# Finishing the last output tile in quarters, and two changes of order in the middle of a fused two-layer kernel

### Which function is being tuned?

```python
def layernorm(x): return (x - mean(x)) / sqrt(var(x) + 1e-5)

x  = L0_attn_data                                   # (2, 8192, 4096) f32
w1 = attn_weight * block_mask                       # 4096 x 4096, a 32x32 block is kept if its mask sum is > 0
x1 = x  + layernorm(layernorm(x) @ w1.T)            # layer 1
w2 = sign(ffn_weight)                               # 4096 x 4096
out = x1 + layernorm(layernorm(x1) @ w2.T + bias)   # layer 2
```

### Which lines change?

Three edits. (1) Of the last tile, seq 15, columns go in quarters of 1024: ScalarE scales and VectorE adds quarters 0, 1 and 2, GpSimd scales and adds quarter 3, and SP's queue stores all four, in the order 0, 3, 1, 2. (2) In units 12 to 15 GpSimd issues `store_x1` between the two halves of the next tile's x loads instead of behind them. (3) In units 15 to 22 ScalarE makes only the first six of the next unit's blocks of signs; blocks 6 and 7 are made at the beginning of the unit that uses them. `normalise` in units 12 to 15 comes after the block steps 2 and 5 instead of 3 and 6.

```diff
+        def last_part(q):
+            return slice(q * 1024, (q + 1) * 1024), f_o(30 + q // 2)[:, (q % 2) * 1024:(q % 2 + 1) * 1024]
...
 @blk.sync
+            for q in (0, 3, 1, 2):
+                if q == 3:
+                    s.wait_ge(sem["fog"], 1)
+                else:
+                    s.wait_ge(sem["fo"], 30 + q + 1)
+                cols, room = last_part(q)
+                s.dma_start(out_d[15 * 128:16 * 128, cols], room).then_inc(sem["stE"], 16)
+            s.wait_ge(sem["stE"], 64)
...
 @blk.vector
-                for h in range(2):
-                    add_residual(8 + i, h)
+                if i < 7:
+                    for h in range(2):
+                        add_residual(8 + i, h)
+            v.wait_ge(sem["ldG3"], 64)
+            for q in range(3):
+                cols, room = last_part(q)
+                v.wait_ge(sem["yt"], 30 + q + 1)
+                v.tensor_tensor(room, room, f_x(15)[:, cols], op=OP.add).then_inc(sem["fo"], 1)
...
 @blk.scalar
+                signs = [unit_block0(u) + b for b in (6, 7) if 16 <= u < 24]
+                signs += [unit_block0(u + 1) + b for b in range(6) if 15 <= u < 23]
                 for b in range(8):
-                    if 15 <= u < 23:
-                        n = unit_block0(u + 1) + b
-                        wait_ring_slot(a, n)
-                        sign_piece(n, 0)
-                        sign_piece(n, 1)
-                    if 12 <= u < 16 and b in (3, 6):
-                        normalise(2 * (u - 12) + (b == 6))
+                    if b < len(signs):
+                        wait_ring_slot(a, signs[b])
+                        sign_piece(signs[b], 0)
+                        sign_piece(signs[b], 1)
+                    if 12 <= u < 16 and b in (2, 5):
+                        normalise(2 * (u - 12) + (b == 5))
...
-            for i in range(8):
+            for i in range(7):
                 scale_y(8 + i, 0)
                 scale_y(8 + i, 1)
+            a.wait_ge(sem["ystat"], 16)
+            for q in range(3):
+                cols, room = last_part(q)
+                if q % 2 == 0:
+                    a.wait_ge(sem["stO%d" % ((30 + q // 2) % 3)], 160)
+                a.activation(room, f_y(15)[:, cols], AF.Identity, bias=NM[:, 15:16], scale=RS[:, 15:16]
+                             ).then_inc(sem["yt"], 1)
...
 @blk.gpsimd
                 if 12 <= u < 16:
                     ta = 2 * (u - 12)
-                    for q in range(4):
-                        load_xp(ta + 1, q)
+                    load_xp(ta + 1, 0)
+                    load_xp(ta + 1, 1)
                     store_x1(ta)
+                    load_xp(ta + 1, 2)
+                    load_xp(ta + 1, 3)
                     if u < 15:
                         load_y1(ta + 2)
-                        for q in range(4):
-                            load_xp(ta + 2, q)
+                        load_xp(ta + 2, 0)
+                        load_xp(ta + 2, 1)
                     store_x1(ta + 1)
                     if u < 15:
+                        load_xp(ta + 2, 2)
+                        load_xp(ta + 2, 3)
                         load_y1(ta + 3)
...
-            for i in range(8):
+            for i in range(7):
                 store_out(8 + i)
...
+            cols, room = last_part(3)
+            g.wait_ge(sem["ldG3"], 64)
+            g.wait_ge(sem["stO1"], 160)
+            g.wait_ge(sem["ystat"], 16)
+            edge(g.tensor_scalar(room, f_y(15)[:, cols], RS[:, 15:16], NM[:, 15:16], OP.mult, OP.add))
+            g.tensor_tensor(room, room, f_x(15)[:, cols], op=OP.add).then_inc(sem["fog"], 1)
```

More of the change, by code:

```diff
@@ L159 @@
          "tr", "tev", "mm", "blk", "ev1", "ev2", "bns", "self", "xp", "x1stat", "x1norm",
-         "ystat", "yt", "fo", "pool"]
-        + ["ldS%d" % i for i in range(STAGES)] + ["ldP%d" % i for i in range(STAGES)]
+         "ystat", "yt", "fo", "pool", "fog", "stE"]
+        + ["ldS%d" % i for i in range(STAGES)] + ["ldP%d" % i for i in (0, 1, 5, 6)]
         + ["ldX%d" % i for i in range(16)] + ["ldH%d" % i for i in range(16)] + ["ldR%d" % i for i in range(NRING)]
@@ L1046, in _ @@
                     load_residual(12 + i)
+            cols, room = last_part(3)
[4 more added lines that the diff above has]
+            g.tensor_tensor(room, room, f_x(15)[:, cols], op=OP.add).then_inc(sem["fog"], 1)
             for k in range(3):
-                g.wait_ge(sem["stO%d" % k], 16 * len(range(k, 32, 3)))
+                g.wait_ge(sem["stO%d" % k], 16 * len(range(k, 30, 3)))
     return nc
```

### What did one profiled run look like?

One profiled execution on the slowest core, in us unless ns is written; L12 is line 12 of the kernel. 1 busy time (PEld: TensorE's weight loads), 2 busy tenths in 40 slices (PEclk: granted clock), 3 DMA queues, 4 the chain that ended last, 5 costly groups with the idle time before them and its releaser, 6 DMA issues.

```text
span 1922.0 us, 25603 instructions; the slowest of 8 cores (1913.1 to 1922.0 us)
## 1 busy us (share of the span) xinstructions
PE 1848.6 (96%) x9216; PEld 872.2 (45%) x9216; DVE 976.0 (51%) x1452; ACT 484.0 (25%) x449; POOL 218.1 (11%) x417
## 2 busy tenths in 40 slices
PE   3889999999999999999989999999999999999996
PEld 2445444444444444444444444444444444444442
DVE  6885777965644421666523454443452333332465
ACT  5437000000000000233463434443410100110032
POOL 4234000000111110111000000000001001000110
PEclk9899999999999999999999999999999999999998
DMA  9994999978998753887689988889845456562383
GB/s 312 324 336 156 303 314 322 320 273 263 290 314 241 249 166 107 287 263 221 223 270 315 281 281 267 272 285 310 275 159 181 163 205 213 181 203 72 141 297 159
DMA packets 121693, 471.49 MB, mean 245 GB/s; under 512 B 13520, under 2 KB 13520, under 8 KB 106208
## 3 DMA queue, kind: packets, MB, share of 16 engines
q1 hardware_dynamic: 85248, 289.44, 47.7%
q0 software_dynamic: 36320, 180.40, 26.7%
HBM read 354.45 MB, written 115.34 MB: 244 GB/s over the span
## 4 chain that ended last, share of the span: by engine, by line
PE 89%; DMA 6%; SPq 2%; ACT 1%; DVE 1%; issue 1%; DVEq 0%; ACTq 0%; POOL 0%; POOLq 0%
PE pb L466 87%; PE pb L453 2%; DMA ST<-w2s 2%; DMA YS<-w1s 2%; DMA ST<-mask 1%; SPq L385 1%; ACT HT L785 1%; SPq L355 1%; DVE RING L629 0%; ACT RING L801 0%; SPq L360 0%; ACT HT L832 0%; DVEq L187 0%; DVE MR L608 0%; ACT ST L824 0%
## 5 line engine op out<-in xcount | busy, mean ns | idle before, releaser
L466 PE MATMUL pb<-RING,HT 128*128 128x512 bf16 (+1 forms) x8192 | 1778.0, 380 | 7.1 <-DVE RING L629 4.4
L466 PEld LDWEIGHTS pb<-RING,HT 128*128 128x128 bf16 x8192 | 801.2, 98 | 971.3 <-issue 15.2
L717 DVE TENSOR_TENSOR YS<-pb,BIA 128x512 bf16<-128x512 f32 x112 | 77.3, 692 | 351.0 <-PE pb L466 350.8
L654 DVE BATCH_NORM_STATS2 BNST<-YS 128x6 f32<-128x512 bf16 x240 | 151.8, 683 | 173.0 <-ACT YS L795 172.7
L795 ACT ACTIVATE YS<-pb 128x512 bf16<-128x512 f32 x128 | 74.9, 599 | 576.1 <-PE pb L466 575.5
L629 DVE TENSOR_TENSOR RING<-ST,ME 128x1024 bf16<-128x1024 f32 x122 | 146.1, 1223 | 110.3 <-PE pb L466 71.2
L801 ACT ACTIVATE RING<-ST 128x1024 fp8e4<-128x1024 f32 x128 | 132.1, 1069 | 174.2 <-DMA ST<-w2s 169.5
L608 DVE TENSOR_REDUCE MR<-ST 128x1 f32<-128x1024 int32 x123 | 147.2, 1215 | 40.4 <-DMA ST<-mask 38.8
L824 ACT ACTIVATE ST<-HT,NM,RS 128x2048 f32<-128x2048 bf16 x32 | 65.5, 2090 | 382.6 <-DVE NM L601 380.8
L785 ACT ACTIVATE HT<-pb 128x1024 bf16<-128x1024 bf16 x128 | 120.9, 1043 | 114.8 <-PE pb L453 114.8
L700 DVE TENSOR_TENSOR HT<-HT,ST 128x1024 bf16<-128x1024 bf16 x64 | 75.6, 1223 | 84.7 <-DMA ST<-x 81.9
(11 more groups left out here) (46 smaller groups left out, 317.7 us busy)
## 6 DMA issues: line engine op xcount, KB each, us to landing
ST<-w2s SPq DMA_DIRECT2D x128, 512.0 KB, 12.6
ST<-mask SPq DMA_DIRECT2D x123, 512.0 KB, 9.8
ST<-w1s SPq DMA_DIRECT2D x122, 512.0 KB, 11.2
ST<-x POOLq DMA_DIRECT2D x64, 512.0 KB, 11.1
out<-ST POOLq DMA_DIRECT2D x32, 1024.0 KB, 6.4
HT<-x SPq DMA_DIRECT2D x26, 1024.0 KB, 25.0
y1d<-YS POOLq DMA_DIRECT2D x32, 512.0 KB, 6.2
c1d<-RING POOLq DMA_DIRECT2D x32, 512.0 KB, 9.8
```

The lines of the kernel that those rows point to most:

```text
L466: ins = t.matmul(bank(b), HT[:, c:c + 128], w[:, e * 512:(e + 1) * 512], start=(first and e == 0), stop=(last and e == 3))
L654: v.bn_stats(BNST[:, c:c + 6], YS[:, i * 512:(i + 1) * 512]).then_inc(sem["bns"], 1)
L717: v.tensor_tensor(YS[:, i * 512:(i + 1) * 512], bank(i), BIA[:, (slab % 2) * 512:(slab % 2) * 512 + 512], op=OP.add).then_inc(sem["ev2"], 1)
```

### How fast was the old version?

| | |
|---|---|
| median of 3 executions | 1925.12 us (1923.22 to 2000.25) |
| profiled execution, its own time | 1924.08 us |
| its span on the slowest core (core 6) | 1922.0 us |
| spans of the eight cores | 1913.1 to 1922.0 us |
| TensorE matmul busy | 1848.6 us, 96% |
| VectorE, ScalarE, GpSimd busy | 51%, 25%, 11% |
| DMA | 244 GB/s of HBM traffic over the span |
| chain that ended last | PE 89%, DMA 6%, SP's queue 2%, ACT 1%, DVE 1% |

### Did it help?

The kernel now needs 0.68% less time.

The changed kernel takes 1911.81 us (median of 6 executions, lowest 1910.65) against 1925.37 us before (6 executions). The ratio is 0.9932, 95% interval 0.9919 to 0.9945: some 13 us faster, well inside 2%. The medians here count every execution, while the ratios and their intervals leave out those in which the cores of a die ran slower at a lower clock. The profiled execution took 1911.64 us; its slowest core is now core 1 with 1910.1 us, and the eight spans run from 1905.7 to 1910.1 us, where they ran from 1913.1 to 1922.0 us.

The account below looks back on a forecast made before the run. TensorE was taken to bound the kernel almost throughout; savings of 4.0, 4.2 and about 4 us made 12.2 us, of which 11 us were taken off, giving 1914 us, from 1908 to 1920.

Parts of the forecast that it names:

- The end of unit 12: End of unit 12: x1 store, issued ahead of two x loads, lands sooner; 2.50 + 1.50 = 4.0 us go.
- The end of unit 15: End of unit 15: with four fewer sign pieces 2.60 + 1.58 = 4.2 us go; second wait stays.
- The tail: Last tile in quarters: last issue at about 1912.2, end 5.5 to 6 us later; saves about 4 us.
- the 12.2 of the sum: Whole kernel: three savings together 12.2 us, taken as 11 us since the slowest core may change during the waits.
- The way to a slower kernel: Units 13 to 16: starved loads put some 11 us before each, about 1965 us; slower by over 2% 0.03.

### Why was the prediction right, and where its terms were off?

The forecast was 1914 us, 11 us off, from 1908 to 1920; 1911.8 us was measured. The main cause is the one it argued: two stalls of TensorE behind ScalarE's late evictions went, largely on one boundary (4.2 to 1.1 us on the mean of the cores) and wholly on the other (3.2 to 0.0 us), and the tail became shorter on every core (14.7 to 11.2 us). These 9.8 us are nearly all of the 9.9 us by which the mean span fell. Putting one edit back at a time agrees. With the tail alone put back the kernel took 1917.2 us (ratio to before 0.9957, interval 0.9939 to 0.9974), with the order of the x1 stores alone put back 1917.2 us (0.9951, 0.9931 to 0.9970), with eight blocks of signs in the unit before, `normalise` staying earlier, 1918.3 us (0.9968, 0.9954 to 0.9982), against 0.9932 (0.9919 to 0.9945) with all. Only the signs' interval is clear of the last one; for the other two it is the traces that show the part, since just the tail or just the first boundary went back. As shares of 1925 us the three are 4.8, 3.7 and 6.9 us. That adds to 15.4 where 13 were measured; each is a difference of two ratios and uncertain by some 4 us to either side (an estimate from their intervals), so it is compatible with a plain sum, and whether there is some overlap is not settled.

The end of unit 12. The step was: the store, issued ahead of two loads of 512 KB, lands sooner, so 4.0 us of wait and slow transposes go. Right on the core it was read from, 4.0 to 0. Why the transposes were slow it did not say: after the wait of 2.50 us they ran at a granted clock of 0.72, while on another core, after a wait of 1.35 us, they ran at 1.00 and took 4.01 us, not 5.24. The stores landed in 9.0 to 10.4 us instead of 12.1 to 15.5 (medians of the cores), and with the order put back they took 11.7 to 14.3 us and all eight cores stalled again, for 3.1 to 6.6 us. But the cure is not whole: three of eight cores kept 1.4 to 4.6 us, and one of them, with 2.5 us, was the slowest of the changed kernel. ScalarE's `normalise` starts when the store lands and needs 3.8 us; where that ends after the unit, TensorE waits.

The end of unit 15. The step was: four sign pieces fewer, so 4.2 us go, and the wait before the fourth tile of unit 16 stays. Right in kind, a little small: on the core it was read from 4.9 us went, since the restart also became shorter, with 2.21 us instead of 2.63 of wait before the fourth tile. That the pieces matter, and not the earlier `normalise`, the prediction did not separate; the runs did. With `normalise` earlier but all eight blocks kept, five cores waited 1.5 to 5.0 us; with the blocks moved but `normalise` late, none did, and the time was 1911.2 us. With all eight blocks kept, the last pieces waited for their loads until 990.85 us on one core, and the evictions, behind them in ScalarE's stream, began at 991.81.

The tail. The step was: 1.2 us of scaling, three adds of 1.1 us, last issue 5 us after the scale is ready, and 5.5 to 6 us from there to the end because the last store moves half as much; 4 us saved. The saving was 3.5 us on the mean of the cores, near the number by luck, for both terms were off and most of the gain has another cause. The three adds took 5.4 us, not 3.3: one of them took 3.15 us, most of it beside GpSimd's add of 3.18 us, the other two 1.2 us each. So the last store went out 6.8 us after the scaling started, hardly sooner than the 7.3 of before. From there to the end it took 4.3 us on the mean of the cores, not 5.5 to 6. The smaller store is only 0.6 us of that gain (4.0 us to its landing instead of 4.6, means of the cores). The other 2.4 us are a term that the prediction did not have: before, GpSimd waited for the last landing and then needed 2.35 us for its closing DRAIN, so 2.7 us passed to the end; with SP waiting in its place it was 0.3 us, on all eight cores. With the tail put back alone the 2.7 us were back, on all eight cores too. With GpSimd's quarter handed to the other two engines, four adds took 4.6 us and the tail 9.5 to 9.7 us on six of eight cores, though the time of the kernel did not change measurably (1913.6 us, ratio 0.9930).

The sizes read as an exclusive use and not as a slowdown: GpSimd's add started 0.02 us after VectorE's first, which took its normal 1.2 us, and ended at 1903.78 us; VectorE's second add, which began at about 1901.7, ended at about 1904.9, some 1.1 us, nearly a normal add, after GpSimd was done. The Trainium skill, "SBUF — State Buffer", section "SBUF: two separate sides", says this: the two engines share one pair of ports, a VectorE operation with two inputs in SBUF contends with a GpSimd operation that reads SBUF, and whichever starts first keeps the pair for its whole instruction. The trace agrees, 3.15 against 1.22 us.

Taking 11 us instead of the 12.2 of the sum, for fear that the slowest core would change, was the wrong way round. Before, the four cores that ended at 1921 us or later had stalls of 7.1 to 11.0 us together after the two units, the three that ended at 1913 had 2.7 to 5.4. The stalls were the larger part of what made them late, though not all: two of the four also reached the end of unit 12 1 to 5 us after the others. So the slowest core gained 11.9 us in the profiles where the mean gained 9.9. It holds beyond one profile: over the executions that the ratios count, the slowest core stood 4.8 and 5.2 us above the mean of the cores in two groups of the kernel before, and 3.0 us in the changed one.

The way to a slower kernel, loads starved behind the store so that some 11 us stood before each of four units, did not happen. The boundaries of units 13 and 14 stayed as they were to 0.01 us, and from the fourth tile of unit 16 to the last scaling it took 900.4 to 902.1 us on every core, before and after.

### What carries over to other kernels?

Where an engine's in-order stream mixes work that waits for a transfer with the eviction that frees the matmul's accumulators, look at what is queued ahead of the eviction at the moment the first accumulator is ready; work that the current unit does not need is better done at the start of the next one, and in this kernel moving it was worth a stall of up to 5 us, and moving the long `normalise` beside it nothing. Read such stalls on every core, since the slowest core may be one that has them all. At the end of a kernel look at what still runs after the last store has landed, and at which engine waits for it: that was the larger part of the tail's gain here. And before giving VectorE's work in part to GpSimd, time both together: two adds with both inputs in SBUF ran one after the other here, so GpSimd's quarter cost the tail a little more than it saved.

### What did the runs show of the hardware?

GpSimd is no free helper for an add: beside it one of VectorE's adds of 128 x 1024 took 3.15 us instead of 1.22. By subtraction GpSimd's own add is some 2.0 us of its recorded 3.18 (an estimate: VectorE's first add, 1.2 us, lay at its beginning).

GpSimd's closing DRAIN took 2.35 us when it came after the last landing, SP's 0.007 us. In the changed kernel GpSimd's ended before the last landing and cost nothing.

The slow transposes after a wait are the clock. Views by stretch around the transposes at the end of unit 12 of the kernel before, core 6 (wait of 2.50 us) and core 1 (1.35 us); columns: stretch, length, busy time and instructions of PE, PEld, DVE, ACT, POOL, then the granted clock, the DMA share and GB/s:

```profile
814.00:820.00 6.00, 5.83 (x68) 5.50 (x69) 5.53 (x11) 6.00 (x12) 1.54 (x2) 0.72 0.23 91
```
```profile
809.00:815.00 6.00, 4.93 (x69) 4.16 (x70) 5.22 (x9) 6.00 (x12) 1.52 (x2) 1.00 0.38 110
```

The first took 5.24 us for its 64 transposes, at 1.2 GHz in a part of the stretch, the second 4.01 us at 2.4 GHz throughout. The length of the wait does not settle it: with the store order put back one core waited 3.29 us there and still transposed in 4.01 us.

The restart after a short stop costs differently from core to core. In both kernels TensorE's stretch from the fourth tile of unit 16 to the last tile's scaling took about 902 us on some cores and 900.35 on others. Views by stretch around that restart, cores 1 and 0 of the changed kernel, both with a wait of 2.12 us (same columns):

```profile
1000.00:1006.00 6.00, 6.00 (x30) 2.69 (x29) 1.90 (x2) 1.54 (x2) 0.00 (x0) 1.00 0.97 288
```
```profile
996.00:1002.00 6.00, 6.00 (x25) 2.53 (x24) 3.65 (x3) 1.32 (x2) 0.49 (x1) 0.83 0.87 234
```

Core 1 stayed at a granted clock of 1.00, which is 2.4 GHz; core 0 was at 0.83 on the mean of this stretch, that is at the 1.2 GHz level in a part of it. After the same stop one core lost 1.7 us to the clock and the other nothing. No run here shows what decides between the two.
